# A pre-computed norm for the next batch, in a pipelined attention and expert kernel: earlier statistics, xn tiles on two engines, the output bias on TensorE

## The chip, the cores and the metric

The kernel runs on one core of a Trainium2 chip. The metric is the device time of one execution in microseconds (us), and the figure for a kernel is the median of its runs. The engines of the core are named as in the profile: PE is TensorE (with PEld, its weight loads), DVE is VectorE, ACT is ScalarE, POOL is GpSimd, SP is SyncE, which only issues DMAs here.

## The reference

Eight batches of 1024 rows of 256 numbers pass through a norm, a sliding-window attention layer with an MLP, and a layer that sends each row through one of eight expert matrices.

```
xn = layernorm(x)                                # no gain, no bias
a  = window_attention(xn)                        # 16 heads of 16, window 64: a query sees 64 keys either way
h  = layernorm(a @ Wo + bo + xn) * g1 + b1
f  = gelu(h @ W1 + c1) @ W2 + c2                 # 256 -> 1024 -> 256
attn_layer = layernorm(f + h) * g2 + b2
e  = argmax(xn @ gate_w.T)                       # one of 8 experts for each row
ffn_layer = xn + xn @ expert_w[e].T
out = x + attn_layer + ffn_layer
```

## The kernel before

Each batch is 8 tiles of 128 rows (`T` = 8). The program is written by hand for each engine as one list of instructions, with semaphores between them; an engine never overtakes within its own list, so the order in the code is the order of the work. `turn(b)` does the attention layer of batch b and, in its gaps, prepares batch b+1 (the neighbour): its norm xn, its queries and keys, its row maxima, its routing and its expert layer. A prologue prepares batch 0. Turn 1, whose times are used below, begins at 288.10 us and ends at 438.35 us. A turn has four parts.

1. **The loop over k** (k = 0 to 33, 32 steps and two to drain). Step k computes transposed scores (PE, line 1243), their exponentials (ACT, line 1026), the band selection (POOL, lines 494 and 499, and DVE, line 760), and two steps later the product with the values (PE, line 1346). For k up to 14 it also computes the plain scores and row maxima of the steps ahead (PE lines 1235 and 1251, DVE line 748, `maxima`); the transposed scores need them as a shift. For the neighbour: `c1_stage` at k = 1 (DVE), its reciprocal root (POOL, `rstd`), `xn_shift` at k = 4 (DVE), the eight xn tiles at k = 5 to 12 (ACT, line 982), the four xn transposes, two at k = 14 and two at k = 15 (PE line 1152), each split into a 16-bit high part (ACT line 988, `xn_high`) and a low part (DVE line 658, `xn_low`), and from k = 17 the query and key products in 24 thirds (`qk_third`).
2. **The b stage**: the heads are normalised and transposed, multiplied by `wo` (PE line 1385), and `b_sum` (DVE line 775) adds the tile `xnbo`, which holds xn + bo and is made by two DMAs (`fill_bo` on SP, an accumulating copy of xn on POOL).
3. **The W1 part of the d stage**: 16 units, each a product of PE (`w1_unit`, lines 1143 to 1146), a gelu on ACT (line 1080), its high part on ACT (line 1039) and its low part on DVE (line 836, `gelu_low`). Unit u reuses one of five PSUM banks, so it waits for `gelu_low` of unit u-5. Between the units PE computes scores of the neighbour (line 1235), which reuse two banks and wait for the previous `maxima` on DVE. The neighbour's routing is a chain of small DVE instructions (lines 703 to 733); when the positions are known, POOL sends the rows of xn to their sorted places by eight indirect DMAs (`send`, line 529).
4. **The W2 part**: W2 products (lines 1433 to 1437) alternate with the neighbour's 15 sorted expert tiles; DVE adds, takes statistics (`f_sum`, `f_stats`) and writes the result (`f_out`, lines 826 and 830); `f_out` of the last tile falls into the next turn, at k = 1.

Where the neighbour's maxima stand on DVE in the W1 part is set by these lines (`W1_STEPS` is 2, 4, 6, ... 14, 15):

```
for u in range(2 * FC):
    gelu_low(b, u)
...
    if u == 1 and not last:
        routing_tiles(b + 1)
    if u in W1_STEPS and not last:
        maxima(b + 1, 2 + W1_STEPS.index(u))
```

The sorted rows (`xs`) and the expert results (`ys`) live in the buffer of xn itself, in tiles 0 to 5 and 6 to 7, so batch b+1 reuses that buffer after its xn was sent.

Of the kernel before, what the change touches and what calls it, by code (L numbers as in the profile page):

```python
# [24 lines left out]
ACT = mybir.ActivationFunctionType  # L25
# [29 lines left out]
def build(nc, x, Wq, bq_c, Wk, bk_c, Wv, bv, Wo, bo, g1_c, b1, W1, c1_c, W2, c2, g2, b2, gateT, expT, b1_c, g1_row, out):  # L55
# [12 lines left out]
    XN_AT = 5  # L68
    XT_AT = 14
    QK_AT = 17  # L70
    RES_AT = XN_AT + T
    assert RES_AT < XT_AT and XT_AT + 2 < QK_AT
# [27 lines left out]
    def thirds_at(k):  # L100

        n = STEPS - QK_AT
        return range(max(0, k - QK_AT) * 24 // n, max(0, k + 1 - QK_AT) * 24 // n) if k < STEPS else range(0)

    with ExitStack() as ctx:
# [20 lines left out]
        bc = sb("bc", [P, 6, D], F32)  # L126
# [8 lines left out]
        xn = sb("xn", [P, T, D], F32)  # L135
        xnbo = sb("xnbo", [P, T, D], F32)
# [43 lines left out]
        xs = xn[:, 0:2 * RUN, :]  # L180
        ys = xn[:, 2 * RUN:T, :]
# [8 lines left out]
        QB, VB = MB, SB  # L190

# [19 lines left out]
        xn_rdy = count("xn_rdy", T)  # L211
# [13 lines left out]
        res_cp, res_x, bo_in, xnbo_in = (count(n, 16) for n in ("res_cp", "res_x", "bo_in", "xnbo_in"))  # L225
# [11 lines left out]
        oT_ev = count("oT_ev", 2 * G)  # L237
# [16 lines left out]
        SVG = wcols(1024, DC * (D + E)).rearrange("p (c d) -> p c d", c=DC)  # L254
        SW = pool0[:, :, :, :].rearrange("p a c t -> p (a c t)").bitcast(F32)
        SW1 = SW[:, 0:DC * F].rearrange("p (c f) -> p c f", c=DC)
        SW2 = SW[:, DC * F:DC * F + FC * D].rearrange("p (c d) -> p c d", c=FC)
        SEX = [t[:, :, :].rearrange("p t d -> p (t d)").rearrange("p (e d) -> p e d", e=E) for t in (res_r, xnbo)]
# [3 lines left out]
        def _(sp):  # L262
# [12 lines left out]
            def load_weights_b():  # L275
                for dst, src in (
# [4 lines left out]
                    (bc[:, 0], bo.partition_broadcast(P)), (bc[:, 2], g2.partition_broadcast(P)),  # L281
                    (bc[:, 4], g1_row.partition_broadcast(P)), (bc[:, 5], c2.partition_broadcast(P)),
# [4 lines left out]
            def load_x(b, first=False):  # L287

                if not first:
                    sp.wait_ge(xn_rdy.sem, xn_rdy.at(b, 0))  # L290
                sp.dma_start(x_sb[:, :, :], x_v[b]).then_inc(x_in.sem, 16)
# [32 lines left out]
            def fill_bo(b):  # L324
                sp.dma_start(xnbo[:, :, :], bc[:, 0:1, :].broadcast_to([P, T, D])).then_inc(bo_in.sem, 16)

            def load_sorted(b, g):
                if g == 0:
                    sp.wait_ge(scat.sem, scat.at(b, 16 * T))
                    sp.wait_ge(xnbo_in.sem, xnbo_in.at(b, 16))  # L330
                    sp.wait_ge(res_x.sem, res_x.at(b, 16))
                if g >= 2:
                    sp.wait_ge(xs_ps.sem, xs_ps.at(b, RUN * (g - 1)))
                sp.dma_start(xs[:, g % 2 * RUN:g % 2 * RUN + RUN, :],
                             xs_dram[g * RUN * P:(g + 1) * RUN * P, :].rearrange("(t p) d -> p t d", p=P)).then_inc(xs_in[g % 2].sem, 16)

            def sorted_tiles(b, x_next=True):
                load_sorted(b, 0)
                load_sorted(b, 1)
                for i in range(NT):  # L340
# [3 lines left out]
                    sp.dma_start(ys_dram[i * P:i * P + P, :], ys[:, i % 2, :]).then_inc(y_st[i % 2].sem, 16)  # L344
# [4 lines left out]
                    if i == 2 and x_next:  # L349
                        load_x(b + 1)  # L350
# [25 lines left out]
            def turn(b, last, x_next=True):  # L376
                max_rows(b, 1)
                if not last:
                    copy_x(b + 1)
# [3 lines left out]
                if not last:  # L383
# [8 lines left out]
                    sp.wait_ge(r1.sem, r1.at(b, T))  # L392
                    fill_bo(b + 1)
                    sorted_tiles(b + 1, x_next)
                store_out(b)
# [11 lines left out]
            fill_bo(0)  # L407
# [9 lines left out]
        def _(pool):  # L417
# [36 lines left out]
            step(nc.gpsimd.memset(ones16[:, :], 1.0))  # L454
            for r in (3 * HD, W + 3 * HD):
# [46 lines left out]
            def residual_xn(b):  # L502
                pool.wait_ge(res_cp.sem, res_cp.at(b, 16))
                pool.wait_ge(xn_rdy.sem, xn_rdy.at(b, T))
                nc.gpsimd.dma_start(res_dram[b], xn[:, :, :], accum_op=ALU.add).then_inc(res_x.sem, 16)

            def residual_b2(b):
                pool.wait_ge(res_x.sem, res_x.at(b, 16))
                nc.gpsimd.dma_start(res_dram[b], bc[:, 3:4, :].broadcast_to([P, T, D]), accum_op=ALU.add).then_inc(res_st.sem, 16)

            def residual_attn(b):
# [1065 lines left out]
```

## Time and profile before

| what | value |
|---|---|
| median of three runs | 1308.81 us (1307.60 to 1309.78) |
| the profiled execution, its own time | 1308.72 us |
| its span in the trace | 1306.9 us, 1.8 us less |
| PE busy | 1139.8 us, 87% of the span |
| DVE, ACT, POOL busy | 896.9, 725.6, 680.2 us |
| first k step of turn 0 | 138.84 us |
| length of a turn, 0 to 6 | 149.2 to 150.9 us |

Busy shares are means over parts with different limits. The chain that ended last follows the work back from the final instruction and names the engine on which each stretch of time was spent. A row of the timeline gives start, length, engine, line, operation, what is written and read, the number of instructions drawn together, and in brackets how long the engine had been idle and what ended the wait.

### The profile page before, as it was taken

How to read it: one execution, taken by the hardware profiler on the slowest of the kernel's cores; microseconds unless marked ns; L12 is line 12 of the kernel's file. 1: busy time of each engine (PE TensorE's matmuls, PEld its weight loads, DVE VectorE, ACT ScalarE, POOL GpSimd, SP SyncE). 2: the span in 40 equal slices, each digit the busy share in tenths (PEclk: the TensorE clock that was granted, in tenths of full speed). 3: DMA queues.
4: the chain of work that ended last, by engine and by line, in shares of the span. 5: the costliest groups of instructions: out<-in, count | busy, mean ns of one | idle time of the engine just before them, and what ended most of it. 6: DMA issues, size and time to landing. Idle time of an engine off the chain costs nothing.

```text
span 1306.9 us, 29771 instructions
## 1 busy us (share of the span) xinstructions
PE 1139.8 (87%) x11726; PEld 674.7 (52%) x11726; DVE 896.9 (69%) x2105; ACT 725.6 (56%) x1498; POOL 680.2 (52%) x856
## 2 busy tenths in 40 slices
PE   0536899899989999899988999899998999899887
PEld 0323446574537536484556646385465746375446
DVE  8664757686677767676676866687576866777455
ACT  1222776448563686538664585627764485636771
POOL 5411674528752575517743376616745287515951
PEclk9957999999999999999999999999999999999989
DMA  8494288235963369234963269333892359422110
GB/s 279 124 236 154 96 172 192 76 105 139 223 148 93 133 142 211 69 122 136 208 144 109 87 148 236 92 115 115 171 194 82 110 139 227 134 74 92 15 20 33
DMA packets 126218, 176.28 MB, mean 135 GB/s; under 512 B 11105, under 2 KB 95969, under 8 KB 122977
## 3 DMA queue, kind: packets, MB, share of 16 engines
q1 hardware_dynamic: 103168, 132.43, 35.5%
q0 software_dynamic: 22912, 41.95, 17.7%
q8 instruction: 95, 1.56, 0.5%
q14 instruction: 43, 0.34, 0.1%
HBM read 82.85 MB, written 85.07 MB: 128 GB/s over the span
## 4 chain that ended last, share of the span: by engine, by line
PE 56%; ACT 13%; POOL 10%; DVE 10%; issue 5%; DMA 3%; another core or an unknown queue 2%; POOLq 0%; ACTq 0%; SPq 0%; DVEq 0%
PE bank L1346 7%; PE bank L1243 5%; PE bank L1143 5%; PE bank L1144 5%; PE bank L1146 4%; PE bank L1437 4%; PE bank L1433 4%; PE bank L1434 4%; PE bank L1235 3%; DVE m_sb L748 3%; ACT pool L1026 3%; PE bank L1211 3%; ACT pool L974 2%; ACT bank L1080 2%; POOL pool L494 2%
## 5 line engine op out<-in xcount | busy, mean ns | idle before, releaser
L1026 ACT ACTIVATE pool<-bank 128x512 f32<-128x512 f32 x512 | 280.6, 607 | 82.0 <-PE bank L1243 79.9
L748 DVE TENSOR_REDUCE m_sb<-bank 128x2 f32<-128x384 f32 x512 | 258.9, 551 | 67.4 <-PE bank L1251 57.1
L494 POOL TENSOR_SCALAR_AFFINE_SELECT pool<-pool 128x512 f32<-128x512 f32 x256 | 196.0, 767 | 111.7 <-ACT pool L1026 111.2
L433 POOL TENSOR_TENSOR rs<-ve,neghalf 128x1 f32<-128x1 f32 x64 | 36.8, 576 | 302.4 <-DVE ve L822 302.4
L1346 PE MATMUL bank<-pool,v_a 128*32 128x256 f32 (+2 forms) x2560 | 155.7, 335 | 11.7 <-POOL pool L499 8.8
L1235 PE MATMUL bank<-k_s,q_s 48*64 48x192 f16 x2048 | 95.1, 262 | 68.9 <-DVE m_sb L748 61.1
L1016 ACT ACTIVATE xn<-bank 128x256 f32<-128x256 f32 x120 | 46.0, 384 | 182.2 <-PE bank L1146 171.3
L1243 PE MATMUL bank<-q_s,k_s 128*128 128x256 f16 (+1 forms) x1024 | 139.9, 275 | 6.9 <-ACT pool L1026 3.8
L836 DVE TENSOR_TENSOR pool<-bank,pool 128x512 f16<-128x512 f32 x128 | 88.1, 688 | 77.4 <-ACT pool L1039 76.9
L499 POOL TENSOR_SCALAR_AFFINE_SELECT pool<-pool 128x512 f32<-128x512 f32 x200 | 130.8, 654 | 0.0
L1080 ACT ACTIVATE bank<-bank,c1c 128x512 f32<-128x512 f32 x128 | 84.7, 661 | 73.8 <-PE bank L1146 44.7
L1433 PE MATMUL bank<-w_h,pool 128*128 128x256 f16 x512 | 115.6, 273 | 0.0
L1434 PE MATMUL bank<-w_l,pool 128*128 128x256 f16 x512 | 115.6, 272 | 0.0
L1235 PEld LDWEIGHTS bank<-k_s,q_s 48*64 48x64 f16 x2048 | 37.7, 107 | 138.8 <-DVE m_sb L748 91.8
L539 POOL DMA_INDIRECT res_r<-ys_dram,pos_y x64 | 99.7, 1558 | 18.4 <-issue 18.4
L1243 PEld LDWEIGHTS bank<-q_s,k_s 128*128 128x128 f16 (+1 forms) x1024 | 53.1, 96 | 104.5 <-ACT pool L1026 76.0
L1346 PEld LDWEIGHTS bank<-pool,v_a 128*32 128x32 f32 x2560 | 52.9, 108 | 89.0 <-issue 32.5
L1143 PE MATMUL bank<-tr_h,w_h 128*128 128x512 f16 x240 | 95.0, 396 | 0.9
L529 POOL DMA_INDIRECT xs_dram<-xn,pos x64 | 63.2, 988 | 61.3 <-DVE pos L724 43.9
L1144 PE MATMUL bank<-tr_l,w_h 128*128 128x512 f16 x240 | 94.5, 394 | 0.0
L760 DVE TENSOR_TENSOR pool<-pool,keep 128x512 f32<-128x512 f32 x56 | 39.2, 700 | 78.7 <-ACT pool L1026 78.7
L1039 ACT ACTIVATE pool<-bank 128x512 f16<-128x512 f32 x128 | 76.6, 599 | 4.4
(174 smaller groups left out, 2441.7 us busy)
## 6 DMA issues: line engine op xcount, KB each, us to landing
pair_dram<-pool SPq DMA_DIRECT2D x96, 256.0 KB
xn<-xs_dram SPq DMA_DIRECT2D x40, 384.0 KB, 3.8
ys_dram<-xn SPq DMA_DIRECT2D x120, 128.0 KB, 1.8
q_s<-pair_dram SPq DMA_DIRECT2D x32, 384.0 KB
k_s<-pair_dram SPq DMA_DIRECT2D x32, 384.0 KB
x_sb<-in_L_attn_x SPq DMA_DIRECT2D x8, 1024.0 KB, 6.2
res_dram<-in_L_attn_x SPq DMA_DIRECT2D x8, 1024.0 KB, 7.4
res_dram<-xn POOLq DMA_DIRECT2D x8, 1024.0 KB, 8.4
```

The lines of the kernel that those rows point to most:

```text
L494: nc.gpsimd.affine_select(out=p, in_=p, compare_op=ALU.is_ge, fill=0.0, base=0, pattern=[[0, 4], [1, 2 * W]], channel_multiplier=-1).then_ ...
L499: nc.gpsimd.affine_select(out=p, in_=p, compare_op=ALU.is_ge, fill=0.0, base=0, pattern=[[0, 4], [-1, 2 * W]], channel_multiplier=1).then_ ...
L748: nc.vector.tensor_reduce(m_sb[:, 4 * g + par:4 * g + 4:2, t], max_bank(j, par)[:, 0:2 * WIN].rearrange("p (h c) -> p h c", h=2), AX.X, AL ...
L1026: nc.scalar.activation(prob[:, (k + 2) % 3, par::2, :], score_bank(k, par)[:, :].rearrange("p (h q) -> p h q", h=2), ACT.Exp, scale=EXP_SC ...
L1080: nc.scalar.activation(UB[u % 5][:, :], UB[u % 5][:, :], ACT.Gelu_apprx_tanh, bias=c1c[:, c:c + 1], scale=1.0 / WS).then_inc(gel.sem, 1)
L1143: nc.tensor.matmul(dst, lh[c], rh[c], start=start and c == 0, stop=False)
L1144: nc.tensor.matmul(dst, lh[c], rl[c], start=False, stop=False)
L1235: return nc.tensor.matmul(out[W * n:W * n + W, i * WIN:i * WIN + WIN], q_s[r, 2 * h + par, q:q + W], k_s[r, h, q - W:q + 2 * W], start=i = ...
L1243: return nc.tensor.matmul(out[:, i * QW:i * QW + QW], k_s[r, h, W + t * P:W + t * P + P], q_s[r, 2 * h + par, t * P:t * P + QW], start=Tru ...
L1346: mm = nc.tensor.matmul(OB[hf][32 * hl:32 * hl + 32, a - hf * HALF:z - hf * HALF], v_a[:, t, 4 * g + hl, :], prob[:, (k + 2) % 3, hl, q0:q ...
L1433: nc.tensor.matmul(dst, gH[hf][:, f, s], w2_h[:, f], start=f == 0, stop=False)
L1434: nc.tensor.matmul(dst, gH[hf][:, f, s], w2_l[:, f], start=False, stop=False)
```

## The change

It edits nine things together.

- `xnbo` and its two DMAs of 1 MB each are gone. PE adds bo: one more 16-bit product `rows16` x `bo3` (128x256) opens each `wo` tile, and `b_sum` adds xn. `bo3`, which is bo in three 16-bit terms, is made in the prologue.
- xn has two buffers, by the parity of the batch; the sorted rows and results of a batch lie in the other one.
- The statistics of batch b+2 are made one turn earlier: `c1_tile` at t = 1 to 4 of W2, `c1_stage` at t = 5, POOL's root after that of t = 5, `xn_shift` at t = 6. The xn tiles of the neighbour now start at k = 1; those of k = 1, 3, 5, 7 are made on ACT, those of k = 2, 4, 6, 8 on DVE.
- The xn transposes with their high and low parts go one per step over k = 14 to 17, with the banks `XTB`; the first query and key thirds go one per step at k = 16, 17, 18, then 21 over k = 19 to 31.
- The first three copies of finished heads (`heads_out`, k = 7, 10, 15) move from ACT to DVE.
- `f_out` is two functions; for the last tile of a batch they stand at k = 2 and k = 3 of the next turn (both were at k = 1).
- On DVE in the W1 part `maxima` stands ahead of `gelu_low` of the same unit; the routing is at u = 2 and, for the experts, u = 5.
- On SP the load of x and the store of the result stand elsewhere in the queue; POOL's residual copies move from k = 13 and 21 to 18 and 26.
- The waits that belong to these: `load_sorted` waits for `r1` of the batch before, the f waits are per tile, the transposes wait for two counts of xn.

```diff
-    XN_AT = 5
+    XN_AT = 1
     XT_AT = 14
-    QK_AT = 17
-    RES_AT = XN_AT + T
+    QK_AT = 16
+    RES_AT = 18
...
+            ahead = min(max(0, k - QK_AT), 3)
+            n = STEPS - QK_AT - 3
+            return ahead + max(0, k - QK_AT - 3) * 21 // n
...
-        xn = sb("xn", [P, T, D], F32)
-        xnbo = sb("xnbo", [P, T, D], F32)
+        xn2 = [sb(f"xn{i}", [P, T, D], F32) for i in range(2)]
+        bo3 = sb("bo3", [P, D], F16)
+        rows16 = sb("rows16", [P, P], F16)
...
-            def fill_bo(b):
-                sp.dma_start(xnbo[:, :, :], bc[:, 0:1, :].broadcast_to([P, T, D])).then_inc(bo_in.sem, 16)
...
-                    sp.wait_ge(xnbo_in.sem, xnbo_in.at(b, 16))
-                    sp.wait_ge(res_x.sem, res_x.at(b, 16))
+                    if b:
+                        sp.wait_ge(r1.sem, r1.at(b - 1, T))
...
-                nc.gpsimd.dma_start(xnbo[:, :, :], xn[:, :, :], accum_op=ALU.add).then_inc(xnbo_in.sem, 16)
...
                 for t in range(T):
                     rstd(b, 2, ve2, rs2, t)
+                    if t == 5 and b < NB - 2:
+                        rstd(b + 2, 0, ve0, rs0)
...
+                if b and t == 2 * RUN - 1:
+                    dve.wait_ge(f2.sem, f2.at(b - 1, 0))
+                if b and t == T - 1:
+                    for sent in y_st:
+                        dve.wait_ge(sent.sem, sent.at(b, 0))
...
+            def heads_out(b, g, hf):
+                dve.wait_ge(pv.sem, pv.at(b, T * g + (5 if hf == 0 else T)))
+                nc.vector.tensor_copy(oT[:, g, hf * HALF:hf * HALF + HALF], OB[hf][:, :]).then_inc(oT_v.sem, 1)
...
-                nc.vector.tensor_tensor(n1[:, t, :], OB[t % 2][:, 0:D], xnbo[:, t, :], ALU.add).then_inc(r1.sem, 1)
+                nc.vector.tensor_tensor(n1[:, t, :], OB[t % 2][:, 0:D], xn(b)[:, t, :], ALU.add).then_inc(r1.sem, 1)
...
                 for u in range(2 * FC):
+                    if u in W1_STEPS and not last:
+                        maxima(b + 1, 2 + W1_STEPS.index(u))
                     gelu_low(b, u)
...
+                    if t == 5 and b < NB - 2:
+                        c1_stage(b + 2)
...
+                        nc.tensor.matmul(OB[t % 2][:, 0:D], rows16[:, :], bo3[:, :], start=True, stop=False)
                         for c in range(DC):
-                            mm = nc.tensor.matmul(OB[t % 2][:, 0:D], aT[:, t % 2, c, :], wo[:, c, :], start=(c == 0), stop=(c == DC - 1))
+                            mm = nc.tensor.matmul(OB[t % 2][:, 0:D], aT[:, t % 2, c, :], wo[:, c, :], start=False, stop=(c == DC - 1))
...
+            c1_stage(1)
+            xn_shift(1)
```

How the order on the engines changes is seen at two places, both of turn 0. The first is DVE in the W1 part of a turn, units 4 to 8. `L836` is `gelu_low`, `L748` is `maxima`. Before:

```order
L836 TENSOR_TENSOR pool<-bank,pool 128x512 [waits g_hi]
L748 TENSOR_REDUCE m_sb<-bank 128x2 [waits S_ps] x2
L836 TENSOR_TENSOR pool<-bank,pool 128x512 [waits g_hi] x2
L748 TENSOR_REDUCE m_sb<-bank 128x2 [waits S_ps] x2
L836 TENSOR_TENSOR pool<-bank,pool 128x512 [waits g_hi] x2
```

In the changed kernel `gelu_low` is at line 873, `maxima` at 776, and 756 to 761 are the experts' routing:

```order
L776 TENSOR_REDUCE m_sb<-bank 128x2 [waits S_ps] x2
L873 TENSOR_TENSOR pool<-bank,pool 128x512 [waits g_hi] x2
L756 TENSOR_TENSOR own<-tiles,tile_no 128x105
L759 TENSOR_REDUCE tef<-own 128x15 [waits route]
L761 CAST te<-tef 128x15 [waits route]
L776 TENSOR_REDUCE m_sb<-bank 128x2 [waits S_ps] x2
L873 TENSOR_TENSOR pool<-bank,pool 128x512 [waits g_hi] x2
```

The pair of maxima has moved up by one `gelu_low`: it used to stand behind that of its own unit, and now stands ahead of it.

The second place is DVE at the start of the loop over k. Before, `L641` to `L647` are the neighbour's statistics:

```order
L748 TENSOR_REDUCE m_sb<-bank 128x2 [waits S_ps]
L641 BN_AGGR mv<-st 128x2 [waits bn0]
L641 BN_AGGR mv<-st 128x2 x7
L643 TENSOR_SCALAR ve<-mv 128x8 [waits ag0]
L748 TENSOR_REDUCE m_sb<-bank 128x2 [waits S_ps] x6
L647 SCALAR_TENSOR_TENSOR nm<-mv,rs 128x8 [waits rs0]
L748 TENSOR_REDUCE m_sb<-bank 128x2 [waits S_ps] x10
L753 TENSOR_SCALAR mT<-bank 32x128 [waits mT_ps]
```

After, `L679` is an xn tile, `L792` a copy of finished heads, `L781` the column maxima of `max_cols`:

```order
L679 TENSOR_SCALAR xn<-x_sb,rs,nm 128x256 [waits nm0]
L776 TENSOR_REDUCE m_sb<-bank 128x2 [waits S_ps] x4
L679 TENSOR_SCALAR xn<-x_sb,rs,nm 128x256
L776 TENSOR_REDUCE m_sb<-bank 128x2 [waits S_ps] x4
L679 TENSOR_SCALAR xn<-x_sb,rs,nm 128x256 [waits f2]
L776 TENSOR_REDUCE m_sb<-bank 128x2 [waits S_ps] x2
L792 COPY pool<-bank 128x512 [waits pv]
L776 TENSOR_REDUCE m_sb<-bank 128x2 [waits S_ps] x2
L679 TENSOR_SCALAR xn<-x_sb,rs,nm 128x256 [waits y_st1,y_st0]
L776 TENSOR_REDUCE m_sb<-bank 128x2 [waits S_ps] x2
L781 TENSOR_SCALAR mT<-bank 32x128 [waits mT_ps]
```

The statistics have left these steps, and four xn tiles and a copy stand between the maxima instead.

## Rows read from the trace of the kernel before

**Rows 1.** The page: busy time by engine, and the chain that ended last.
```profile
PE 1139.8 (87%) x11726; PEld 674.7 (52%) x11726; DVE 896.9 (69%) x2105; ACT 725.6 (56%) x1498; POOL 680.2 (52%) x856
...
PE 56%; ACT 13%; POOL 10%; DVE 10%; issue 5%; DMA 3%; another core or an unknown queue 2%; POOLq 0%; ACTq 0%; SPq 0%; DVEq 0%
```

**Rows 2.** Windows of turn 1: length, busy PE, PEld, DVE, ACT, POOL, clock, DMA share, GB/s.
```profile
288.10:318.30 30.20, 28.43 (x424) 13.52 (x421) 21.93 (x54) 25.94 (x51) 23.75 (x37) 1.00 0.50 142
344.10:364.10 20.00, 18.93 (x144) 15.94 (x142) 13.34 (x44) 10.63 (x33) 13.23 (x10) 1.00 1.19 225
364.10:399.30 35.20, 28.71 (x223) 12.55 (x224) 24.40 (x57) 22.45 (x38) 20.11 (x26) 0.95 0.41 113
399.30:438.35 39.05, 38.93 (x411) 32.05 (x408) 30.61 (x84) 12.13 (x32) 3.89 (x7) 1.00 0.34 106
```

**Rows 3.** Timeline of PE in W1 of turn 1, line 1235: its waits.
```profile
374.37 0.36 PE L1235 MATMUL bank<-k_s,q_s 48*64 48x192 f16 x8 [1.06 <-DVE m_sb L748]
...
390.99 0.54 PE L1235 MATMUL bank<-k_s,q_s 48*64 48x192 f16 x8 [2.79 <-DVE m_sb L748]
...
398.62 0.36 PE L1235 MATMUL bank<-k_s,q_s 48*64 48x192 f16 x8 [1.24 <-DVE m_sb L748]
```

**Rows 4.** Timeline of DVE in W1 of turn 1, lines 836 and 748.
```profile
388.13 0.69 DVE L836 TENSOR_TENSOR pool<-bank,pool 128x512 f16<-128x512 f32 x1 [3.15 <-ACT pool L1039]
389.31 0.69 DVE L836 TENSOR_TENSOR pool<-bank,pool 128x512 f16<-128x512 f32 x1 [0.49 <-ACT pool L1039]
389.92 1.01 DVE L748 TENSOR_REDUCE m_sb<-bank 128x2 f32<-128x384 f32 x2
```

**Rows 5.** Timeline of POOL and ACT in W1 of turns 1 and 3.
```profile
375.45 1.07 POOL L529 DMA_INDIRECT xs_dram<-xn,pos  x1 [4.88 <-DVE pos L724]
...
386.81 0.66 ACT L1080 ACTIVATE bank<-bank,c1c 128x512 f32<-128x512 f32 x1 [4.22 <-remote]
...
675.79 1.07 POOL L529 DMA_INDIRECT xs_dram<-xn,pos  x1 [7.03 <-DVE pos L724]
...
687.14 0.66 ACT L1080 ACTIVATE bank<-bank,c1c 128x512 f32<-128x512 f32 x1 [4.21 <-remote]
```

**Rows 6.** Timeline of PE, line 1243: steps 0 and 14, turns 1 and 7.
```profile
288.10 0.61 PE L1243 MATMUL bank<-q_s,k_s 128*128 128x256 f16 x4
310.80 0.61 PE L1243 MATMUL bank<-q_s,k_s 128*128 128x256 f16 x4
...
1188.36 0.61 PE L1243 MATMUL bank<-q_s,k_s 128*128 128x256 f16 x4
1209.66 0.61 PE L1243 MATMUL bank<-q_s,k_s 128*128 128x256 f16 x4
```

**Rows 7.** Timeline of the k loop, turn 1: an `f_out` instruction and an xn tile.
```profile
291.44 0.73 DVE L826 SCALAR_TENSOR_TENSOR xn<-xn,mv,bc 128x256 f32<-128x256 f32 x1
298.07 0.60 ACT L982 ACTIVATE xn<-x_sb,nm,rs 128x256 f32<-128x256 f32 x1 [0.56 <-DVE nm L647]
```

**Rows 8.** One line, the prologue's xn tiles on DVE: ns min/median/max, first and last start.
```profile
L651 DVE TENSOR_SCALAR xn<-x_sb,rs,nm x8: 396/496/8141, 15.5 to 40.9; 128x256 f32<-128x256 f32 x8
```

**Rows 9.** Timeline of POOL in the prologue, beside those tiles.
```profile
16.06 7.89 POOL L452 MEMSET q_s<- 128x9216 f32 x1
```

**Rows 10.** Timeline of turn 1 at k = 14: two high and two low parts.
```profile
312.43 1.08 ACT L988 ACTIVATE tr_h<-bank 128x512 f16<-128x512 f32 x2
313.06 1.29 DVE L658 TENSOR_TENSOR tr_l<-bank,tr_h 128x512 f16<-128x512 f32 x2 [0.18 <-ACT tr_h L988]
```

**Rows 11.** Timeline of PE: 16-bit products of 128x256 in turn 0, end to end.
```profile
263.32 0.27 PE L1433 MATMUL bank<-w_h,pool 128*128 128x256 f16 x1
263.43 0.27 PE L1434 MATMUL bank<-w_l,pool 128*128 128x256 f16 x1
```

**Rows 12.** Timeline of DVE in the prologue: a step on the bias, a wait during the send.
```profile
75.23 0.42 DVE L609 TENSOR_TENSOR bc<-bc,bank 128x256 f32<-128x256 f32 x1 [2.17 <-PE bank L1136]
...
102.11 1.02 DVE L748 TENSOR_REDUCE m_sb<-bank 128x2 f32<-128x384 f32 x2 [2.88 <-remote]
```

More of the change, by code:

```diff
@@ L545, in turn @@
                     band(b, k)
-                    if k == XN_AT - 2 and not last:
-                        rstd(b + 1, 0, ve0, rs0)
                     if k == RES_AT and not last:
@@ L568, in _ @@
             pool.wait_ge(prep.sem, N_PREP_D)
+            rstd(1, 0, ve0, rs0)
             for b in range(NB - 1):
@@ L624, in weights_d @@
             def weights_d():
-                step(nc.vector.tensor_tensor(bc[:, 5], bc[:, 5], rows, ALU.add))
+                step(nc.vector.tensor_tensor(bc[:, 3], bc[:, 3], rows, ALU.add))
                 assert done == N_PREP_D, done
@@ L865, in d_stage @@
                             xs_low(b + 1, i)
-                    if t >= TH and b < NB - 2:
-                        for i in range(2 * (t - TH), 2 * (t - TH) + 2):
+                    if 1 <= t < 5 and b < NB - 2:
+                        for i in range(2 * (t - 1), 2 * (t - 1) + 2):
                             c1_tile(b + 2, i)
@@ L877, in d_stage @@
                         maxima(b + 1, LEAD - T + t)
+                    if t == 5 and b < NB - 2:
+                        c1_stage(b + 2)
                     if last or t < T - 1:
-                        f_out(b, t)
+                        f_centre(b, t)
+                        f_add(b, t)
+                    if t == 6 and b < NB - 2:
+                        xn_shift(b + 2)
             def turn(b, last):
@@ L886, in turn @@
                         maxima(b, k - 1 + LEAD)
-                    if k == 1 and b:
-                        f_out(b - 1, T - 1)
-                    if k == XN_AT - 4 and not last:
-                        c1_stage(b + 1)
+                    if k == 2 and b:
+                        f_centre(b - 1, T - 1)
+                    if k == 3 and b:
+                        f_add(b - 1, T - 1)
+                    if XN_AT <= k < XN_AT + T and (k - XN_AT) % 2 and not last:
+                        if k - XN_AT == 1:
+                            dve.wait_ge(nm0.sem, nm0.at(b + 1, 1))
+                        xn_tile(b + 1, k - XN_AT)
+                    if k < LEAD and k >= LAG + 5 and (k - LAG) % T == 5:
+                        heads_out(b, (k - LAG) // T, 0)
+                    if LAG < k < LEAD and (k - LAG) % T == 0:
+                        heads_out(b, (k - LAG) // T - 1, 1)
                     if k == LEAD:
@@ L894, in turn @@
                         band(b, k)
-                    if k == XN_AT - 1 and not last:
-                        xn_shift(b + 1)
-                    if XT_AT <= k < XT_AT + 2 and not last:
-                        for u in range(2 * (k - XT_AT), 2 * (k - XT_AT) + 2):
-                            xn_low(b + 1, u)
+                    if XT_AT <= k < XT_AT + 4 and not last:
+                        xn_low(b + 1, k - XT_AT)
                     if not last:
@@ L1048, in turn @@
                         heads_out(b, (k - LAG) // T - 1, 1)
-                    if XN_AT <= k < XN_AT + T and not last:
+                    if XN_AT <= k < XN_AT + T and (k - XN_AT) % 2 == 0 and not last:
                         xn_tile(b + 1, k - XN_AT)
-                    if XT_AT <= k < XT_AT + 2 and not last:
-                        for u in range(2 * (k - XT_AT), 2 * (k - XT_AT) + 2):
-                            xn_high(b + 1, u)
+                    if XT_AT <= k < XT_AT + 4 and not last:
+                        xn_high(b + 1, k - XT_AT)
                 heads_out(b, G - 1, 1)
@@ L1495, in turn @@
                         scores(b, k - 1 + LEAD)
-                    if XT_AT <= k < XT_AT + 2 and not last:
-                        for u in range(2 * (k - XT_AT), 2 * (k - XT_AT) + 2):
-                            xn_transposes(b + 1, u)
+                    if XT_AT <= k < XT_AT + 4 and not last:
+                        xn_transposes(b + 1, k - XT_AT)
                     if k >= LAG:
```

160 lines of the change are left out of this document (90 added, 70 removed).

## The prediction

> **What bounds the kernel now.** I read the page first. PE is busy for 87% of the span and holds 56% of the chain that ended last, with ACT, POOL and DVE at 10 to 13% each [rows 1]. So PE sets the pace, but not all the time, and the next question is where it waits. The windows of turn 1 answer that [rows 2]. W2 is full: PE is busy for 38.93 of 39.05 us. The b stage is nearly full, with 18.93 of 20.00. The first 18 steps of the loop have 28.43 of 30.20. W1 has only 28.71 of 35.20, and it is the one window whose granted clock is below 1 (0.95). So 6.5 us a turn lie open in W1, 1.8 in those loop steps, 1.1 in the b stage, and none in W2. The timeline of W1 then names the releaser: PE stands before the neighbour's scores for 1.06, 2.79 and 1.24 us, each time until a maximum on DVE is done [rows 3]. W1 is therefore the place to look for a gain, and W2 and the b stage are places where any added PE work is paid in full.
>
> **W1, seven turns.** The change puts `maxima` ahead of `gelu_low` of the same unit. The 1.06 wait is the scores of unit 4, whose bank is held until the maxima of unit 2; these stood behind that unit's `gelu_low` and the routing. The 1.24 wait has the same form without the routing. With the maxima a place further up both should close, since what they need, the previous scores, was finished long before. For the 2.79 wait the rows on DVE show how much the place is worth: one `gelu_low` ended at 388.13 + 0.69 = 388.82, then DVE waited for ACT and did another, and the maxima came only at 389.92 [rows 4]. Moved up, they start at 388.82, 1.1 us earlier. What is left of the 2.79 stays, because the `gelu_low` at 388.13 was itself 3.15 us late on ACT, and ACT in turn 4.22 us on something that the profile calls remote [rows 5]. Together 1.06 + 1.1 + 1.24 = 3.4 us a turn, which I take.
>
> Two bounds. That remote wait ends 386.81 - 375.45 = 11.36 us after the first indirect DMA of the send in turn 1, and 687.14 - 675.79 = 11.35 us after it in turn 3 [rows 5]. If its end is tied to the send, and the send starts where it did, then what is won ahead of it is waited away again: 1.06 falls out and 2.34 is left. If, on the other side, the whole 2.79 closes, the three waits give 5.1. The cost of moving is that `gelu_low` comes one pair of maxima later, 1.01 us [rows 4], and `w1_unit` needs its bank five units on. DVE is busy for 24.40 of the 35.20 us [rows 2], so there are 10.8 us of cover; without it 1.01 would be paid for each of the 8 pairs.
>
> **The loop over k, seven turns.** The last turn has no neighbour, and it shows what the neighbour's norm costs there. From step 0 to step 14 turn 1 takes 310.80 - 288.10 = 22.70 us and the last turn 1209.66 - 1188.36 = 21.30 [rows 6]: 1.40 us at most are to be had. The change leaves statistics and root to the turn before, splits `f_out` (two instructions of 0.73 in a row [rows 7]) over two steps, and takes four tiles of 0.60 [rows 7] and three head copies from ACT. It adds four tiles on DVE. Their price stands only in the prologue: 0.40 at least, 0.50 in the median [rows 8]. So DVE gets 4 x 0.4 = 1.6 and the three head copies, 2.1 by the nearest row of 512 elements (0.69 [rows 4]). It loses the ten instructions of `c1_stage` and `xn_shift`: no row has one alone, nothing to 10 x 0.42 = 4.2 by a step of 256 elements [rows 12], and I take 1.0, since theirs are 2 or 8 wide. It is busy for 21.93 of 30.20 us there [rows 2], so the cover is 8.3. I take a gain of 1.2 up to step 14, with 0.5 to 1.4 as bounds.
>
> Behind it stands a loss. The first query third now comes at k = 16, when the second low part has just been started. A pair of high parts takes 1.08 and a pair of low parts 1.29 [rows 10], so a high part of 0.5, a low part of 0.7 and the tile-long ACT instruction ahead of them (0.6, like [rows 7]) are a chain of 1.8 us. A step is 22.70 / 14 = 1.6, and half of it is gone when the transposes are done. I charge 0.8 (nothing to 1.5): the loop gives 1.2 - 0.8 = +0.4 net, between +1.4 and -1.0. Spreading the thirds otherwise moves the same PE work between steps and is put at nothing.
>
> **The b stage, all eight turns.** Eight more 16-bit products of 128x256. Such a product starts 0.11 us after the one before it (263.32, 263.43) and takes 0.27 alone [rows 11]. PE is full here, so 8 x 0.11 = 0.88 us a turn are lost, 2.2 at most. The wait for `xnbo` goes, but it falls on DVE, which has 13.34 of 20.00 us busy here [rows 2]; nothing is won. The buffer that `b_sum` reads changes, not its size.
>
> **W2, seven turns.** `c1_tile` moves to t = 1 to 4, and `c1_stage` and `xn_shift` come in. DVE has 30.61 of 39.05 us busy [rows 2], so the 1.0 is covered by 8.4; without that cover it would be paid. POOL's extra root is one instruction among 3.89 us of work. Nothing, at worst -0.3.
>
> **Queues.** On SP the load of x now stands ahead of the sorted rows and the store behind the next maxima; `load_sorted` no longer waits for the bias DMAs. What follows the store in its queue is needed a whole turn later. On POOL the send stood behind an accumulating copy of 1 MB, and now does not; it waited for the positions anyway, 4.88 and 7.03 us [rows 5], so it starts when they are ready, as before. Later residual copies have the rest of a turn to land. All at nothing.
>
> **The prologue, once.** Seven more serial steps on DVE at 0.42 [rows 12] cost 2.9. The first send no longer follows the bias copy, so its stretch moves; the 2.88 remote wait [rows 12] may go, worth about 2. `c1_stage`, a root and `xn_shift` at its end cost about 1. Sum -2 to +3; I put it at nothing.
>
> **Sum.** 7 x (3.4 + 0.4) - 8 x 0.88 = 26.6 - 7.0 = 19.6 us. The profiled execution took 1308.72 us, 0.1 below the median of 1308.81. 1308.7 - 19.6 = 1289.1.
>
> **A rule against this change.** In the prologue one xn tile on DVE took 8.14 us instead of 0.40 [rows 8], and POOL ran an instruction of 7.89 us from 16.06 on, among these tiles [rows 9]. So a tile on DVE can be held until POOL's instruction has ended. The Trainium skill ("SBUF — State Buffer", section "Who interferes with whom") says why: a tensor_scalar in a mode with two ports takes a port pair that it shares with GpSimd, and whoever comes second blocks fully until the first is finished. By that rule, and the trace agrees with the 8.14 us, the tiles are not all 0.4 in a loop where POOL is nearly always busy.
>
> In the loop POOL has 37 instructions in 23.75 us, 0.64 each [rows 2]. So a tile costs 0.40 to 0.40 + 0.64 = 1.04: by the shorter 1.6 a turn for four, by the longer 4.2. Both stay below the 8.3 us of cover, and I keep the sum. The longer price is why I take 1.2 and not the full 1.40 from the loop.
>
> **Rivals.**
> (a) *Slower.* POOL starts the next selection before a waiting tile gets in, and the tile is held over several of them. Then the maxima behind it in DVE's list come late, and PE's scores and POOL's selections with them. Four tiles that each wait for three selections of 0.64 and run 0.40 are 9.3 us; with 2.1 for the heads and less 1.0 that is 10.4 against 8.3 of cover. If half of the cover lies where no tile is, 10.4 - 4.2 = 6.2 are lost, and with the 1.4 that leave the loop 4.8 a turn: 1308.7 - 7 x 3.4 + 7.0 + 7 x 4.8 = 1325. It is slower from a loss of (23.8 - 7.0 + 2.6) / 7 = 2.8 us a turn on. For it speaks the 8.14 us tile; against it, that every selection waits for an exponential, so POOL pauses for 6.45 of 30.20 us [rows 2]. 0.10.
> (b) *No change.* The move of the maxima does not shorten W1: PE waits for the later `gelu_low` instead, and only 1 us a turn is left, which the eight products take: 7 x 1.0 - 7.0 = 0, 1309. Against it speak DVE's 10.8 idle us. 0.05.
> (c) *Swallowed.* The remote wait is tied to the send, W1 gives 2.34 and the loop nothing: 1308.7 - 16.4 + 7.0 = 1299, up to 1306 with dearer products. 0.09.
> (d) *Faster still.* The remote wait was the copy of 1 MB ahead of the send, and goes with it. Then the rest of the 2.79 closes (1.7), with half of what the clock of 0.95 costs (0.05 x 35.2 = 1.8 [rows 2]): 7 x 2.6 more, 1271. For it speaks that the wait always follows the send; against it, that the eight indirect DMAs of 1.07 each stay and may be the cause alone. 0.14.
>
> **Chances.** The forecast, 1278 to 1299, has 0.62. Faster by over 0.2% (2.6 us, about what a measurement of this kernel can tell from no change) are the forecast, (c) and (d): 0.85. Same is (b), 0.05, slower is (a), 0.10. A range of 1270 to 1306 leaves out (a), (b) and about half of (d).
>
> **What the changed profile would show.** In W1 of a turn, the scores at the places of 1.06 and 1.24 start without a wait, the middle one waits about 1.7 us, and the part takes 31.8 instead of 35.2 us. The b stage is 20.9 us. Step 14 comes about 21.5 us after step 0, and PE stops before the first query third at k = 16. Tiles on DVE in steps 2 to 8 are 0.40 to 1.04 long. Tiles over 2 us, with PE waiting for maxima at k = 3 to 9, would prove (a); an ACT wait still 11.35 us after the first indirect DMA would show the remote wait tied to the send. I am wrong if W1 keeps its 35 us.

## The result, and the profile after

The changed kernel takes 1283.78 us in the median of eight runs (1279.0 to 1285.9) against 1309.74 us for the kernel before in the same comparison. The ratio is 0.9799 with a 95% interval of 0.9784 to 0.9814, so 26 us were won where 19.6 were forecast. The profiled execution has a span of 1283.1 us against 1306.9, and the rest of this section explains these 23.8 us.

The page of the changed kernel, busy time and the chain that ended last:

```profile
PE 1142.6 (89%) x11790; PEld 680.8 (53%) x11790; DVE 926.0 (72%) x2164; ACT 704.8 (55%) x1446; POOL 677.0 (53%) x850
...
PE 65%; DVE 18%; ACT 7%; POOL 4%; issue 3%; another core or an unknown queue 1%; DMA 1%; SPq 0%; POOLq 0%; DVEq 0%; ACTq 0%
```

Against [rows 1] the busy time of PE is nearly the same; it stands still for less time. PE's share of the chain goes from 56 to 65%. The windows of turn 1 say where (columns as in [rows 2]: first 18 steps of the loop, b stage, W1, W2):

```profile
286.80:316.82 30.02, 28.03 (x426) 14.09 (x423) 23.06 (x49) 23.37 (x44) 22.00 (x36) 1.00 0.34 112
342.20:362.67 20.47, 19.58 (x152) 16.61 (x151) 13.34 (x44) 10.66 (x33) 13.22 (x10) 1.00 1.15 243
362.67:393.95 31.28, 28.76 (x224) 12.59 (x225) 23.71 (x57) 21.98 (x37) 17.84 (x24) 0.95 0.35 98
393.95:433.43 39.48, 39.20 (x411) 31.89 (x408) 31.69 (x94) 12.69 (x34) 6.98 (x10) 1.00 0.26 79
```

W1 is the one part that became much shorter, 35.20 to 31.28 us. In this turn the b stage and W2 are each about 0.45 us longer. Taken over all eight turns, by the starts of the parts in the two traces:

| part | change of the span, us | forecast, us |
|---|---|---|
| prologue | -1.5 | 0 |
| loop over k | +0.9 (turn 0 +4.7, turns 1 to 6 -0.57 each, turn 7 -0.3) | -2.8 |
| b stage | +3.0 | +7.0 |
| W1 | -27.8 | -23.8 |
| W2 | +1.6 | 0 |
| sum | -23.8 | -19.6 |

The 1.5 us of the prologue are not told from chance: in the kernels below that leave it as the change has it, it takes 135.9 to 140.1 us, and here 137.3.

The timeline of PE in W1 of turn 1, line 1284 (which was 1235), has two waits for maxima left, where the kernel before has the three of [rows 3] and a fourth of 0.47:

```profile
375.42 0.36 PE L1284 MATMUL bank<-k_s,q_s 48*64 48x192 f16 x8 [0.46 <-DVE m_sb L776]
...
386.69 0.36 PE L1284 MATMUL bank<-k_s,q_s 48*64 48x192 f16 x8 [1.91 <-DVE m_sb L776]
```

The 1.91 stands in the place of the 2.79. Three engines together show where it comes from (POOL's first indirect DMA of the send, PE's last instruction ahead of the maxima, and the maxima on DVE):

```profile
374.13 1.09 POOL L545 DMA_INDIRECT xs_dram<-xn,pos  x1 [11.21 <-DVE pos L752]
...
381.80 0.28 PE L1300 MATMUL bank<-mask,ident 64*64 64x256 bf16 x4
...
385.61 1.02 DVE L776 TENSOR_REDUCE m_sb<-bank 128x2 f32<-128x384 f32 x2 [2.33 <-remote]
```

PE had finished the scores at 382.08, and DVE starts on them only at 385.61, 3.5 us later; for the last 2.33 of these it is idle. That is 385.61 - 374.13 = 11.48 us after the first DMA of the send, nearly the distance of 11.36 and 11.35 in [rows 5]. The wait has moved from ACT to DVE and is still there.

### The profile page after: what moved, and what is told of

The parts are those of the page before. It is cut to its first block, busy times and chain, and to the rows that moved or that the text cites. A ratio compares the mean times of both kernels' runs of the same rounds, so it can differ in the third digit from the quotient of the medians.

```text
span 1283.1 us, 29961 instructions
## 1 busy us (share of the span) xinstructions
PE 1142.6 (89%) x11790; PEld 680.8 (53%) x11790; DVE 926.0 (72%) x2164; ACT 704.8 (55%) x1446; POOL 677.0 (53%) x850
## 4 chain that ended last, share of the span: by engine, by line
PE 65%; DVE 18%; ACT 7%; POOL 4%; issue 3%; another core or an unknown queue 1%; DMA 1%; SPq 0%; POOLq 0%; DVEq 0%; ACTq 0%
PE bank L1397 9%; PE bank L1292 7%; PE bank L1191 5%; DVE m_sb L776 5%; PE bank L1194 5%; PE bank L1192 5%; PE bank L1284 4%; PE bank L1489 4%; PE bank L1486 3%; PE bank L1485 3%; PE bank L1437 3%; DVE pool L873 3%; PE bank L1224 2%; ACT pool L1020 2%; PE bank L1260 2%
## 5 line engine op out<-in xcount | busy, mean ns | idle before, releaser
L513 POOL TENSOR_SCALAR_AFFINE_SELECT pool<-pool 128x512 f32<-128x512 f32 x256 | 200.9, 788 | 81.3 <-ACT pool L1073 80.1
L518 POOL TENSOR_SCALAR_AFFINE_SELECT pool<-pool 128x512 f32<-128x512 f32 x200 | 140.2, 701 | 0.0
L1292 PEld LDWEIGHTS bank<-q_s,k_s 128*128 128x128 f16 (+1 forms) x1024 | 55.9, 96 | 98.3 <-ACT pool L1073 67.0
L788 DVE TENSOR_TENSOR pool<-pool,keep 128x512 f32<-128x512 f32 x56 | 47.0, 839 | 54.5 <-ACT pool L1073 54.0
```

What stands on the lines that cost most here:

```text
L513: nc.gpsimd.affine_select(out=p, in_=p, compare_op=ALU.is_ge, fill=0.0, base=0, pattern=[[0, 4], [1, 2 * W]], channel_multiplier=-1).then_ ...
L518: nc.gpsimd.affine_select(out=p, in_=p, compare_op=ALU.is_ge, fill=0.0, base=0, pattern=[[0, 4], [-1, 2 * W]], channel_multiplier=1).then_ ...
L1292: return nc.tensor.matmul(out[:, i * QW:i * QW + QW], k_s[r, h, W + t * P:W + t * P + P], q_s[r, 2 * h + par, t * P:t * P + QW], start=Tru ...
```

## The experiments

**The order of DVE alone.** The kernel before, with only this edit:

```diff
                 for u in range(2 * FC):
+                    if u in W1_STEPS and not last:
+                        maxima(b + 1, 2 + W1_STEPS.index(u))
                     gelu_low(b, u)
...
-                    if u in W1_STEPS and not last:
-                        maxima(b + 1, 2 + W1_STEPS.index(u))
```

(and the routing at u = 2 and u = 5, as in the change).

> The kernel before, with only the order of VectorE in the W1 part taken from the change (maxima ahead of gelu_low, routing at unit 2 and 5). Theory, the order alone carries the gain: W1 falls from 35.2 to 31 to 32 us a turn and the loop, the b stage and W2 stay at 56.0, 20.0 and 39.0, so 7 x 3.5 = 25 us less, about 1284. Rival 1, the order is swallowed by the remote wait unless the copy of 1 MB ahead of the send goes too: W1 stays above 34, at most 7 us less, 1302 or more. Rival 2, the gain is the earlier norm's: W1 unchanged, 1309.

Measured: 1282.82 us, ratio 0.9791 (0.9768 to 0.9814), level with the whole change. The first theory holds and both rivals fall. W1 of turn 1 is 30.48 us, and the loop and the b stage are those of before (55.98 and 20.02). W2 is a little longer, 39.2 to 40.3 us where the kernel before has 38.9 to 39.6, 3.0 us in all; in turn 1 DVE waits 0.97 us for POOL at its head, which comes back in the last experiment. The window of W1 in turn 1, at a clock of 1.00:

```profile
362.44:392.92 30.48, 27.27 (x223) 12.14 (x224) 23.88 (x57) 21.95 (x38) 17.97 (x23) 1.00 0.43 124
```

The timeline of the same part has the first DMA of the send, the two waits that the profile calls remote, and the longest of PE's waits:

```profile
373.92 1.07 POOL L529 DMA_INDIRECT xs_dram<-xn,pos  x1 [5.54 <-DVE pos L724]
...
381.16 1.25 DVE L748 TENSOR_REDUCE m_sb<-bank 128x2 f32<-128x384 f32 x2 [2.03 <-remote]
...
384.02 0.66 ACT L1079 ACTIVATE bank<-bank,c1c 128x512 f32<-128x512 f32 x1 [4.25 <-remote]
...
387.02 0.36 PE L1234 MATMUL bank<-k_s,q_s 48*64 48x192 f16 x8 [1.39 <-DVE m_sb L748]
```

The copy of 1 MB ahead of the send is still in this kernel, so it is not what makes the gain. The remote waits are there with it as without it, though here they end 7.24 and 10.10 us after the first DMA.

**The order undone.** The changed kernel with the old order in W1 (the diff above, reversed).

> The changed kernel with the old order of VectorE in the W1 part. Theory: W1 is back at about 35 us in each of seven turns, 7 x 3.7 = 26 us more than the changed kernel's 1284, about 1310, no better than before. Rival 1 and 2, the other edits carry the gain: at most 7 us more, under 1291.

Measured: 1307.73 us, ratio 0.999 (0.9971 to 1.0009): no difference from before. W1 of turn 1 is back at 34.00 us, with PE waits of 1.06, 0.48, 2.38, 1.41 and 1.24 before the scores. So all the other edits of the change, taken together, gain and lose the same amount as long as W1 keeps its old order.

**All xn tiles on ACT, or all on DVE.** Two kernels, with the condition on the step's parity removed on one engine and the tiles removed from the other:

```diff
-                    if XN_AT <= k < XN_AT + T and (k - XN_AT) % 2 == 0 and not last:
+                    if XN_AT <= k < XN_AT + T and not last:
                         xn_tile(b + 1, k - XN_AT)
```

> The changed kernel with all eight xn tiles of k = 1 to 8 on ScalarE. Theory, the move to VectorE matters: two exponentials and a tile are 1.7 to 1.8 us on ScalarE and steps 1 to 8 take 1.75 instead of 1.51 where they have a tile that VectorE made, so 1 to 1.6 us a turn, 7 to 11 us more, 1291 to 1295. Rival, ScalarE has room and the earlier statistics did it: within 2 us of the changed kernel.

> The changed kernel with all eight xn tiles on VectorE. Theory, a tile takes 0.4 to 0.7 us on VectorE beside GpSimd's selections: 1.0 of maxima and 0.4 to 0.7 just fit into a step of 1.51, so 0 to 4 us more, 1284 to 1288. Rival, each tile is held for a whole selection (1.04 us): steps 1 to 8 take 2.0 instead of 1.5, 4 us a turn, 28 us more, about 1312.

Measured: 1282.72 us, ratio 0.9792 (0.9767 to 0.9817), with all on ACT, and 1284.17 us, 0.9796 (0.9771 to 0.9821), with all on DVE. My theory of the first is wrong: steps 3 to 8 take 1.51 us each with all eight tiles on ACT too, so ACT has room for them there. For the second the theory holds. Steps 1 to 9 keep their length, and DVE is late only once, for the column maxima at k = 10. The wait below is what the loop gets from it, 56.04 us a turn instead of 55.41:

```profile
305.79 0.28 PE L1332 MATMUL bank<-ident,m_sb 128*32 128x128 f32 x1 [0.74 <-DVE m_sb L776]
```

**The eight products left out.** The changed kernel without `rows16` x `bo3`:

```diff
-                        nc.tensor.matmul(OB[t % 2][:, 0:D], rows16[:, :], bo3[:, :], start=True, stop=False)
```

> The changed kernel without the extra product of the b stage: bo is left out of the sum. It measures what the eight products cost. Theory: the b stage falls from 20.46 to 20.02 us, 8 x 0.44 = 3.5 us less than the changed kernel, about 1280. Rival, as predicted from the spacing: 0.88 a turn, 7 us less, 1277. Rival, PE had room there and the 0.44 have another cause: b stage unchanged, 1284.

Measured: 1278.15 us, ratio 0.9771 (0.9739 to 0.9804). The b stage is 20.02 us again (the window below, to be held against the 20.47 above), so the products cost 0.45 us a turn, half of the 0.88 that their spacing gave, as this run's theory said.

```profile
340.44:360.46 20.02, 18.95 (x144) 15.96 (x143) 13.34 (x44) 10.64 (x33) 13.25 (x10) 1.00 1.17 240
```

**The first third a step later.**

```diff
-    QK_AT = 16
+    QK_AT = 17
```

> The changed kernel with the first query and key thirds at k = 17, 18, 19 instead of 16, 17, 18 (21 over k = 20 to 31). Theory: the 0.85 us wait of TensorE for the second low part at k = 16 goes, with the step of 3.11 us, and comes back nowhere: the loop falls from 55.4 to 54.5 us, 7 x 0.85 = 6 us less, about 1278. Rival: the step waits for the exponentials that the high parts delay anyway, and the thirds only crowd later steps: within 2 us of 1284.

Measured: 1280.63 us, ratio 0.978 (0.9751 to 0.9808), which overlaps with the changed kernel. The theory is wrong about the loop. Step 16 falls from 3.11 to 2.46 us and step 18 starts after 29.38 instead of 30.02, but the 21 thirds now crowd into 12 steps, and the whole loop takes 55.55 us against 55.41.

**The statistics of batch 1 earlier in the prologue.**

```diff
             for t in range(T):
                 for i in tiles_at(t):
                     xs_low(0, i)
...
+                if 1 <= t < 5:
+                    for i in range(2 * (t - 1), 2 * (t - 1) + 2):
+                        c1_tile(1, i)
                 maxima(0, LEAD - T + t)
-            for t in range(T):
-                c1_tile(1, t)
-            c1_stage(1)
-            xn_shift(1)
+                if t == 5:
+                    c1_stage(1)
+                if t == 6:
+                    xn_shift(1)
```

> The changed kernel with the statistics of batch 1 made inside the prologue's last loop instead of behind it (c1_tile at t = 1 to 4, c1_stage at 5, xn_shift at 6). Theory: turn 0 loses 4.4 us in its steps 2 to 4, because VectorE and GpSimd still make batch 1's root there while GpSimd's selections wait behind it; the loop of turn 0 falls from 59.8 to 55.4 us, 4 to 5 us less, about 1279. Rival: the late x of batch 1 or the sorted tiles hold the prologue up by as much, 1284.

Measured: 1280.06 us, ratio 0.9784 (0.9754 to 0.9813). The theory holds: the loop of turn 0 takes 55.03 us instead of 59.78. In the changed kernel POOL's root for batch 1 stood in that loop, its selections behind it, and PE's first product with the values behind those. From 141.97 us on the granted clock was 0.50 for 6.83 us besides, as the window in the last line shows, so the 4.7 us are the waits and the clock together; with the early statistics the clock stays at 1.00 there.

```profile
140.28 1.69 POOL L447 TENSOR_TENSOR rs<-ve,neghalf 128x8 f32<-128x8 f32 x1 [52.72 <-DVE ve L665]
...
143.23 0.87 PE L1397 MATMUL bank<-pool,v_a 128*32 128x192 f32 x8 [2.38 <-POOL pool L518]
...
141.97:148.80 6.83, 5.57 (x56) 2.11 (x56) 4.46 (x9) 4.22 (x8) 5.15 (x9) 0.50 0.86 300
```

**The send spread out.** Behind each of the eight indirect DMAs POOL does one multiply of the residual, which it did after the send before.

```diff
                                                  in_=xn(b)[:, t, :], in_offset=None).then_inc(scat.sem, 16)
+                    if between is not None:
+                        between(t)
```

> The changed kernel with one multiply of the residual (0.69 us on GpSimd) behind each of the eight indirect DMAs of the send, so that these start every 2.0 us instead of every 1.28. It tests what the remote waits are tied to. Theory: they end when a DMA of the send is through, 1.42 us each and queued; spread out the queue does not build up, the waits of ScalarE and VectorE at 11.4 us after the first DMA vanish or shrink below 1 us, and TensorE waits 0.5 us instead of 1.9 there. The send ends 5.5 us later, so the first sorted tiles of W2 may be late by up to 3 us: 1272 to 1300. Rival: the waits belong to the point in W1 and not to the send, and stay at the same place: 11.4 us after the first DMA. Rival: they are tied to the end of the send, and move out with it, to 16 us after the first.

Measured: 1298.95 us, ratio 0.9921 (0.9892 to 0.995), slower than the changed kernel, but for the second reason that the theory gave. No wait in this trace is called remote any more. In W1 of turn 1 PE's only wait before scores is one of 0.46, and then the rows come late, at the head of W2:

```profile
378.97 1.09 POOL L547 DMA_INDIRECT xs_dram<-xn,pos  x1 [11.23 <-DVE pos L759]
...
381.00 1.01 POOL L547 DMA_INDIRECT xs_dram<-xn,pos  x1 [0.17 <-issue]
...
398.30 0.66 PE L1267 MATMUL bank<-ident,xn 128*128 128x128 f32 x2 [3.37 <-DMA xn<-xs_dram]
```

So the remote waits belong to the send when its DMAs follow each other closely. Neither of the two rivals holds, as the waits neither stay nor move. A smaller gap should keep the one and avoid the other, which the next kernels test.

**The send paced.** A quarter of such a multiply (128x64, 0.33 us) behind each DMA; the other six tiles follow after the send.

```diff
+                t, part = divmod(i, 4)
+                c = slice(part * 64, part * 64 + 64)
+                nc.gpsimd.tensor_tensor(n1[:, t, c], n1[:, t, c], bc[:, 2, c], ALU.mult).then_inc(...)
```

> The changed kernel with a quarter of a residual multiply (128x64) on GpSimd behind each indirect DMA of the send, so that these start every 1.42 us or a little more, instead of every 1.28 (the changed kernel) or 1.95 (the spread send). Theory, the remote waits come from DMAs of the send that queue up: they vanish as in the spread send, and the rows are not later, since the last DMA was through 8 x 1.42 us after the first already. W1 falls from 30.4 to about 28 us, 7 x 2.4 = 17 us less, 1264 to 1270. Rival, it needs real gaps between the DMAs: the waits stay, 1280 to 1284. Rival, the rows are late as in the spread send: a wait for the sorted rows at the head of W2, 1285 or more.

> The changed kernel with the paced send and the early statistics of batch 1 together. Theory: they touch different places and add up, 4 to 5 us below the paced send alone, 1260 to 1266. Rival: the gain of the early statistics is not additive, within 2 us of the paced send.

> The kernel before with the paced send alone and its old order on VectorE. It asks how much of the 2.79 us wait of before was the send's and how much the order's. Theory: the 4.22 us wait of ScalarE goes, the 2.79 us wait shrinks to the 1.1 us that the order costs, the waits of 1.06 and 1.24 stay: W1 falls from 35.2 to about 32.5 us, 7 x 2.7 = 19 us less, about 1290. Rival: VectorE's order alone sets that wait, W1 stays at 35, 1309.

Measured: the changed kernel paced takes 1266.99 us, ratio 0.9685 (0.9639 to 0.9731). With the early statistics as well it takes 1262.14 us, 0.9646 (0.9605 to 0.9687), the fastest version here, about 20 us below the changed kernel by the ratios. The kernel before, paced, takes 1284.09 us, 0.9813 (0.9772 to 0.9854). All three forecasts hold, the third with a larger gain than expected. Two of their reasons do not, as is said below. The window of W1 in turn 1 of the first:

```profile
361.22:389.36 28.14, 27.05 (x224) 12.15 (x224) 24.01 (x58) 22.58 (x38) 15.40 (x24) 1.00 0.39 108
```

Its timeline on POOL and at the head of W2 on PE:

```profile
374.31 1.01 POOL L553 DMA_INDIRECT xs_dram<-xn,pos  x1 [0.17 <-issue]
...
375.85 1.00 POOL L553 DMA_INDIRECT xs_dram<-xn,pos  x1 [0.17 <-issue]
...
389.11 0.41 PE L1273 MATMUL bank<-ident,xn 128*128 128x128 f32 x2 [0.48 <-DMA xn<-xs_dram]
```

The DMAs start 1.54 us apart, W1 is 28.1 us, and only 0.48 us of waiting for the rows is added. The theory took 1.42 us for each DMA (11.36 / 8) and a queue that builds up when they come every 1.28. The packet records show no such queue: with the closely issued DMAs of turn 1, the packets of the first DMA end 2.18 us after its issue, and those of the eighth 2.05 after its own, 11.1 us after the first issue. So the pacing works, and not for that reason.

In the kernel before, pacing leaves the waits that the order makes and takes the middle one away whole, where the theory left 1.1 us of it to the order:

```profile
369.94 0.36 PE L1248 MATMUL bank<-k_s,q_s 48*64 48x192 f16 x8 [1.06 <-DVE m_sb L761]
...
373.58 0.36 PE L1248 MATMUL bank<-k_s,q_s 48*64 48x192 f16 x8 [0.47 <-DVE m_sb L761]
...
389.17 0.36 PE L1248 MATMUL bank<-k_s,q_s 48*64 48x192 f16 x8 [1.22 <-DVE m_sb L761]
```

W1 is 30.16 us there, and W2 is longer for it, 40.0 to 40.6 us: DVE waits 1.98 us for POOL at its head in turn 1.

**Order and pacing on the kernel before.** The first experiment and the paced send together, without the rest of the change.

> The kernel before with two things only: VectorE's order of the change in the W1 part and the paced send. It asks what all other edits of the change (earlier statistics, tiles on VectorE, second xn buffer, bo on TensorE) are worth when W1 no longer hides them. Theory: nothing in sum, W1 at 28.1 us and the other parts as before, 1309 - 7 x 7.0 = 1260, plus up to 0.8 a turn that W2 waits for the sorted rows, 1260 to 1267, level with the changed kernel's paced version (1267). Rival: the earlier norm is worth 1.4 us a turn after all, 1274 or more.

Measured: 1295.74 us, ratio 0.9906 (0.9878 to 0.9935). The theory is wrong, and the time lies where the rival had it (1274 or more), but not for the rival's reason, since the loop takes 55.96 us as before. W1 is 28.1 us as the theory says, but W2 takes 41.7 to 45.3 us instead of 39. DVE stands at its head:

```profile
397.23 0.42 DVE L753 TENSOR_TENSOR pool<-bank,pool 128x256 f16<-128x256 f32 x1 [4.23 <-POOL pool L530]
...
397.79 0.28 PE L1155 MATMUL bank<-ex_h,pool 128*128 x1 [3.00 <-DVE pool L753]
```

Line 530 is the last part of `residual_mlp` on POOL. The kernel before waits for all eight tiles of it ahead of the first tile of W2; the change lets `f_sum` wait tile by tile (`h_rdy.at(b, T + t + 1)`). POOL is through with that part about 33 us after the start of W1, in the first experiment, in the paced kernel before and here. As long as W1 takes 30 us or more, little is left to wait for, 0.97 and 1.98 us in the first two; at 28 us it is 4.23. The clock adds to it: in turns 2 and 5, where the granted clock stayed at 1.00 in W2, it takes 42.14 and 41.70 us, and in the other five, where it was 0.50 for 3.4 to 6.8 us, 43.66 to 45.28. So the rest of the change, worth nothing as W1 stands, is worth 1295.74 - 1266.99 = 29 us, once W1 is short. That it is the waits alone, and none of the other edits, was not tried by itself.

## Where the prediction was right and where it was not, point by point

- **W1.** The step held as a whole: the scores after the first and the last of the three waits start without one, and W1 gives 3.9 us a turn where 3.4 were forecast. The order alone does it. In the middle the sum was put together wrongly. The remote wait still ends about as far behind the send's first DMA (11.48 us), as the first bound had it, so the 1.06 won ahead of it was waited away. In its place the move itself was worth more than its 1.1. From the end of the remote wait to PE's next scores it was 390.99 - 386.81 = 4.18 us before, over two units of gelu and the maxima, and it is 386.69 - 385.61 = 1.08 after, as the wait now ends at the maxima themselves. That 1.91 is left where about 1.7 was forecast is therefore luck in part. The split of the 2.79 into 1.1 for the order and 1.7 for the send is not borne out, since pacing takes the whole of it away under the old order.
- **Rival (c), swallowed,** had its condition right and its price wrong: it left 2.34 of W1, and the shorter way behind the remote wait made it 3.9. **Rival (d)** named the right wait and the wrong cause: the copy ahead of the send has nothing to do with it, and pacing the eight DMAs takes it away. What I held against that rival, that these DMAs may be the cause alone, is what the runs bear out.
- **The loop.** The gain up to step 14 was sized well: 1.46 us (22.70 to 21.24) against 1.2. The loss behind it is 1.28 us at first, because the wait of 0.85 at k = 16 is followed by longer steps: 8.79 us for steps 14 to 17 against 7.51. The steps after these win 0.39 back, which leaves 0.9 against the 0.8 charged. In turns 1 to 6 the loop gains 0.57 us against 0.4. What I gave as its reason was wrong in part: the tiles on DVE contribute nothing, since all eight on ACT are as fast. Which of the other edits in these steps gives the 1.46 was not tried.
- **Missed: turn 0.** I charged about 1 us to the prologue for batch 1's statistics. They cost 4.7 us in the loop of turn 0, clock included, since they were late for POOL's queue and not only for DVE's. The early statistics give that back. The prologue itself I put at nothing although its terms, 2.9, -2 and 1, add up to a loss of 1.9; what it became is within chance.
- **The b stage.** The price was 0.45 us a turn and not 0.88, in seven turns and not eight (turn 7 takes 20.31 us, 20.35 before). PE's busy time there grows by 0.65 us (18.93 to 19.58) and its idle time falls from 1.07 to 0.89. So the term was mis-sized twice: a product adds 0.08 us of busy time (0.65 / 8) and not 0.11, and the stage was not full.
- **W2** lost about 0.4 us a turn in turns 0 to 5, where I had nothing, with 8.4 us of DVE's idle time for cover. Turn 6 prepares no statistics, as no batch b+2 follows it, and there W2 takes 38.92 us where turns 0 to 5 take 39.41 to 39.75. So it is the work for batch b+2; which of its instructions was not tried. The window of W2 in turn 6:

```profile
1127.36:1166.28 38.92, 38.80 (x410) 32.06 (x408) 28.47 (x76) 12.70 (x34) 5.21 (x9) 1.00 0.26 80
```

- **Rival (a)** asked what a tile on DVE costs beside POOL. The timeline of DVE and POOL in turn 1 answers it:

```profile
291.29 0.84 DVE L858 SCALAR_TENSOR_TENSOR xn<-xn,mv,bc 128x256 f32<-128x256 f32 x1
291.80 0.82 POOL L513 TENSOR_SCALAR_AFFINE_SELECT pool<-pool 128x512 f32<-128x512 f32 x1
292.05 0.72 DVE L679 TENSOR_SCALAR xn<-x_sb,rs,nm 128x256 f32<-128x256 f32 x1
...
294.57 0.63 POOL L513 TENSOR_SCALAR_AFFINE_SELECT pool<-pool 128x512 f32<-128x512 f32 x1
294.97 0.40 DVE L679 TENSOR_SCALAR xn<-x_sb,rs,nm 128x256 f32<-128x256 f32 x1
295.16 0.71 POOL L518 TENSOR_SCALAR_AFFINE_SELECT pool<-pool 128x512 f32<-128x512 f32 x1
```

The tile of 0.72 us ends at 292.77, 0.15 us after the selection that ended at 292.62, so it was held up. That of 0.40 ends at 295.37, 0.17 after the one that ended at 295.20, but it is as short as the shortest of the prologue [rows 8], so nothing of it shows as a wait. Of the 28 tiles that DVE makes in the turns, 20 take 0.40 or 0.41 us and the longest 0.72; with all 56 on DVE the longest takes 0.72 too. So no tile is held over two selections, and the price is within the forecast 0.40 to 1.04. The rule of the Trainium skill ("SBUF — State Buffer", section "Who interferes with whom") that the second of the two engines blocks until the first has finished agrees with the tile of 0.72, and the one of 0.40 does not test it. The selection that begins beside a tile pays too, 0.71 instead of 0.63. What kept the rival away is that most tiles start late in a selection, the second one above 0.23 us before its end, and that DVE has room.

## What to carry to other kernels

Before moving a norm or a copy, look for the instruction that stands in the wrong place in an in-order queue: one place further up on DVE, with the routing moved beside it, was worth as much as the whole of this change. An edit that gains nothing can still be what lets the next one gain: look at what each removed wait hides behind it, and try pairs. When a wait is called remote, measure its end against the starts of other engines' work. A constant distance names a suspect, and an experiment that moves the suspect, like the spread send, decides.

## What the runs showed of the hardware

- While POOL issues eight indirect DMAs 1.28 us apart, PE's semaphore increments can arrive late. In the changed kernel PE ended the scores at 382.08, and the trace has their two increments at 385.58 and 385.62. In the kernel before a product of W1 ended at 382.97 and its increment came at 386.78, 3.8 us later, while the increments of ACT and DVE that the trace has from about that time (382.59 and 383.32) came within 0.02. In W1 the longest wait ends at 11.34 to 11.39 us after the first DMA in six of seven turns before, and at 11.46 to 11.54 in all seven after; in turn 1 of the order alone the two ends are 7.24 and 10.10, so the place is not fixed. At 1.54 and at 2.0 us apart, with a multiply of POOL between, W1 has no such wait. Whether a pause without the multiply would do, and why PE's increments are held, was not settled.
- The granted clock fell to 0.50 (1.2 GHz) for 3.4 us in W1 of six of seven turns, behind PE's middle wait of 2.08 to 2.79 us (before) and 1.89 to 1.97 us (after). In turn 5 before, behind 2.79 us, and in turn 0 after, behind 1.91, it stayed at 1.00 (2.4 GHz), and so it did in every W1 of the order alone. The first line is the window after the 1.91 wait of turn 1; the others are W1 of turn 5 before and of turn 0 after, at 33.81 and 29.80 us. Against the 35.20 and 31.28 of turn 1 in each, with the same waits, the fall costs about 1.4 us, before and after alike.

```profile
388.00:389.00 1.00, 1.00 (x3) 0.30 (x2) 1.00 (x3) 0.19 (x1) 1.00 (x3) 0.50 1.10 387
...
965.41:999.22 33.81, 27.28 (x224) 12.14 (x224) 24.40 (x57) 22.45 (x38) 20.11 (x26) 1.00 0.46 120
...
217.54:247.34 29.80, 27.15 (x224) 12.15 (x225) 23.78 (x57) 22.15 (x38) 16.34 (x22) 1.00 0.36 102
```
